# First image: the next pass's rows through the spare PSUM bank, and a tile's two halves of step sizes from two banks

**Profile.** The page is one execution under the profiler, slowest core; times in us unless marked ns, Lnnn a source line. Parts: engine busy times, 40 slices in busy tenths (PEclk is TensorE's granted clock), DMA queues, the critical chain, the costliest instruction groups (busy, mean ns, idle before and its releaser), DMA issues.

```text
span 4521.5 us, 26449 instructions
## 1 busy us (share of the span) xinstructions
PE 3552.3 (79%) x8960; PEld 1647.1 (36%) x9068; DVE 3293.0 (73%) x2096; ACT 2003.7 (44%) x2076; POOL 3081.6 (68%) x1423
## 2 busy tenths in 40 slices
PE   5655565467899998476999898376998986889999
PEld 2222222135434333145334343154343332644444
DVE  6898888989788787888788887898888886210000
ACT  2434344343565655354555555344655554211111
POOL 3787677788788887788788888798888886000000
PEclk8777777778799999677899999687999998989999
DMA  2111111101222222111222232101222221012222
GB/s 80 48 47 43 42 42 57 48 33 55 74 94 93 93 96 105 55 37 55 88 89 98 89 106 83 57 33 54 98 98 94 100 100 64 22 35 70 77 77 70
DMA packets 79295, 316.23 MB, mean 70 GB/s; under 512 B 9116, under 2 KB 16172, under 8 KB 79160
## 3 DMA queue, kind: packets, MB, share of 16 engines
q1 hardware_dynamic: 79160, 314.53, 20.2%
HBM read 306.57 MB, written 7.93 MB: 70 GB/s over the span
## 4 chain that ended last, share of the span: by engine, by line
PE 32%; DVE 28%; POOL 13%; ACT 13%; issue 12%; another core or an unknown queue 1%; DMA 0%; POOLq 0%; SPq 0%; DVEq 0%; ACTq 0%
DVE h L933 16%; PE ps L1434 10%; PE ps L1452 9%; POOL h L502 7%; POOL acc L518 6%; DVE dbu L918 6%; ACT ps L608 5%; PE ps L1182 3%; PE ps L1301 3%; ACT L608 2%; DVE dtu L909 2%; PE ps L1224 2%; ACT hid L727 1%; ACT L727 1%; PE ps L1333 1%
## 5 line engine op out<-in xcount | busy, mean ns | idle before, releaser
L502 POOL TENSOR_TENSOR h<-h,cbc 128x1024 f32<-128x1024 f32 (+1 forms) x768 | 1582.6, 2063 | 580.5 <-DVE h L933 578.4
L933 DVE TENSOR_TENSOR_SCAN h<-ps,dbu 128x1024 f32<-128x1024 f32 x768 | 1755.6, 2286 | 206.7 <-ACT ps L608 183.7
L608 ACT ACTIVATE ps<-dt,ch 128x1024 f32<-128x1024 f32 x768 | 858.8, 1118 | 1643.2 <-DVE h L933 1641.3
L518 POOL TENSOR_TENSOR acc<-acc,h 128x1024 f32<-128x1024 f32 x620 | 1465.3, 2376 | 146.4 <-DVE h L944 88.7
L1452 PE MATMUL ps<-hid,ring 128*128 128x512 f32 x2304 | 1087.5, 614 | 2.8 <-issue 1.2
L1434 PE MATMUL ps<-xln,ring 128*128 128x512 f32 x2304 | 1073.0, 610 | 14.1 <-DVE h L944 10.6
L918 DVE TENSOR_TENSOR dbu<-dtu,ps 128x1536 f32<-128x1536 f32 (+2 forms) x576 | 898.5, 1560 | 217.3 <-PE ps L1267 160.4
L1452 PEld LDWEIGHTS ps<-hid,ring 128*128 128x128 f32 x2304 | 448.6, 196 | 557.4 <-issue 530.4
L1434 PEld LDWEIGHTS ps<-xln,ring 128*128 128x128 f32 x2304 | 452.9, 197 | 537.2 <-issue 529.7
L1267 PE MATMUL ps<-bcs,sel 128*128 128x512 bf16 (+2 forms) x501 | 195.2, 390 | 341.6 <-DVE dbu L918 262.1
L727 ACT ACTIVATE hid<-ps,b_sb 128x512 f32<-128x512 f32 x384 | 253.4, 685 | 440.0 <-PE ps L1434 438.2
(11 more groups left out here) (129 smaller groups left out, 2235.8 us busy)
## 6 DMA issues: line engine op xcount, KB each, us to landing
ring<-in_wpk SPq DMA_DIRECT2D x192, 768.0 KB, 4.2
cbc<-c_rows SPq DMA_DIRECT2D x256, 512.0 KB, 3.7
spare<-in_x SPq DMA_DIRECT2D x7, 1536.0 KB, 8.2
out<-x SPq DMA_DIRECT2D x4, 1536.0 KB, 5.3
ring<-qk_rows SPq DMA_DIRECT2D x4, 576.0 KB, 6.0
ring<-in_wqkv SPq DMA_DIRECT2D x4, 576.0 KB, 7.1
tmp<-in_gmat SPq DMA_DIRECT2D x4, 448.0 KB, 4.0
u<-in_x SPq DMA_DIRECT2D x1, 1536.0 KB, 9.3
```

What stands on the lines that cost most here:

```text
L502: pool.tensor_tensor(h[:, j, first:], h[:, j, first:], cbc[:, n % 2, first:], ALU.mult).then_inc(hc_done, 1)
L518: pool.tensor_tensor(acc[:, j, :], so_far[:, j, :], h[:, j, :], ALU.add).then_inc(acc_done, count)
L608: act.activation(banks(DA, 2), dt[:, k % 2, j, :], ACT.Exp, scale=nega[:, j, n + k * N:n + k * N + 1]).then_inc(da_done, 1)
L933: dve.tensor_tensor_scan(rev(h[:, j, :], k), rev(banks(DA, 2), k), rev(dbu[:, n % 2, j, :], k), 0.0, ALU.mult, ALU.add).then_inc(scan_done, 1)
```

**Starting point.**

- time, median of 3 runs: 4522.96 us (4521.86 to 4524.62)
- profiled execution: 4523.6 us, span 4521.5 us
- mean granted TensorE clock: 0.867
- busy, share of the span: PE 79%, DVE 73%, POOL 68%, ACT 44%
- page, chain that ended last: PE 32%; DVE 28%; POOL 13%; ACT 13%; issue 12%
- L608 ACT ACTIVATE (decay, 128x1024): 1118 ns each
- L608 ACT ACT_TABLE_LOAD: x186, 1283 ns each
- L933 DVE scan (128x1024): 2286 ns each

**Computes.**

```
x_dbl = einsum("bkdl,kcd->bkcl", xs, x_proj_weight)     # per direction k: 12 + 16 + 16 rows
dts, Bs, Cs = x_dbl[:, :, :R], x_dbl[:, :, R:R+N], x_dbl[:, :, R+N:]
dts = einsum("bkrl,kdr->bkdl", dts, dt_projs_weight)
dt  = softplus(dts + dt_projs_bias)                     # "step sizes"
for l in positions:                                     # N = 16 states n for each channel d
    h[d,n] = h[d,n] * exp(dt[d,l] * A[d,n]) + dt[d,l] * u[d,l] * B[n,l]
    y[d,l] = sum_n h[d,n] * C[n,l]
...
t = t + attention(layernorm(t)); t = t + experts(layernorm(t))
```

**Change tried.** In the first image, the new rows of passes 1 to 3 and of the second image's first pass go through bank PO instead of RB, with two semaphores of their own (`first_full`, `first_free`). ScalarE copies them between its second and third decay of a state instead of after the third, and VectorE then takes the second input product before the third scan, as in other states. Of a tile's step sizes, the first half is put into PO and the second into RB, before the second third of the B row is broadcast, and ScalarE takes both between the second and third decay; before, both went through PO one after the other, on either side of the third decay. The copies of the split (`split_middle`, `split_last`) move behind the third decay, and `split_rest` on VectorE moves from state 8 to state 9. The other images keep their order.

```diff
--- before.py
+++ after.py
@@ -138,6 +138,8 @@
         acc_init = sem("acc_started")
         row_full = sem("row_bank_full")
         row_free = sem("row_bank_free")
+        first_full = sem("first_image_rows_full")
+        first_free = sem("first_image_rows_split")
         c_store = sem("c_rows_stored")
         c_full = [sem(f"c_row_loaded_{i}") for i in range(2)]
         split_step = sem("split_step")
@@ -272,6 +274,13 @@
         def sums_use(b, stat):
             return stat if is_int(b, 0) else x_use(b * K + (GN_K - K), SUM_N + stat)
 
+        def from_first(b, k):
+
+            return 0 < b * K + k <= K
+
+        def first_use(b, k, s):
+            return (b * K + k - 1) * NH + s
+
         def rows_at(b, k, n):
 
             return n - ROW_N if n - ROW_N in range(NH) and following(b, k) else None
@@ -292,7 +301,7 @@
             for k in range(K):
                 for n in range(N - 1):
                     order.append(("b", k, n + 1, 0))
-                    if rows_at(0, k, n) is not None or sums_at(0, k, n) is not None:
+                    if sums_at(0, k, n) is not None:
                         order.append(("x", k, n))
                     order += [("b", k, n + 1, 1), ("b", k, n + 1, 2)]
                 if k + 1 < K:
@@ -391,7 +400,10 @@
 
             def c_rows_store(b, k):
 
-                sp.wait_ge(row_free, rows_use(b, k, NH - 1) + 2)
+                if from_first(b, k):
+                    sp.wait_ge(first_free, first_use(b, k, NH - 1) + 1)
+                else:
+                    sp.wait_ge(row_free, rows_use(b, k, NH - 1) + 2)
                 sp.dma_start(c_rows[k % 2], xd[N:BC, :]).then_inc(c_store, 16)
 
             def c_row_load(b, k, n):
@@ -578,13 +590,20 @@
                 part = slice(s * HALF, (s + 1) * HALF)
                 if s == 0 and not first_of_all(b, k):
                     act.wait_ge(c_store, kk * 16)
-                act.wait_ge(row_full, rows_use(b, k, s) + 1)
-                act.activation(xd[:, part], banks(RB), ACT.Copy)
-                act.activation(bcs[:, k % 2, part], banks(RB), ACT.Copy).then_inc(split_step, 1)
+                if from_first(b, k):
+                    act.wait_ge(first_full, first_use(b, k, s) + 1)
+                else:
+                    act.wait_ge(row_full, rows_use(b, k, s) + 1)
+                rows = banks(PO if from_first(b, k) else RB)
+                act.activation(xd[:, part], rows, ACT.Copy)
+                act.activation(bcs[:, k % 2, part], rows, ACT.Copy).then_inc(split_step, 1)
 
             def split_middle(b, k):
 
-                act.wait_ge(row_free, rows_use(b, k, NH - 1) + 2)
+                if from_first(b, k):
+                    act.wait_ge(first_free, first_use(b, k, NH - 1) + 1)
+                else:
+                    act.wait_ge(row_free, rows_use(b, k, NH - 1) + 2)
                 act.activation(bcs[MID:, k % 2, :], rest[MID:, :], ACT.Copy).then_inc(split_step, 1)
 
             def split_last(b, k):
@@ -632,17 +651,22 @@
                     turn_image(b, n)
                 if not after:
                     return
+                if is_int(b, 0):
+                    if rows_at(b, k, n) is not None:
+                        copy_rows(*after, rows_at(b, k, n))
+                    if n - DT_N in range(CT):
+                        step_sizes(*after, n - DT_N, 0, PO)
+                        step_sizes(*after, n - DT_N, 1, RB)
+                    return
                 if n == DT_N:
                     split_middle(*after)
                 if n == DT_N + 1:
                     split_last(*after)
-                if n - DT_N in range(CT) and is_int(b, 0):
-                    step_sizes(*after, n - DT_N, 0, PO)
 
             def second_window(b, k, n):
 
                 after = following(b, k)
-                if rows_at(b, k, n) is not None:
+                if rows_at(b, k, n) is not None and not is_int(b, 0):
                     copy_rows(*after, rows_at(b, k, n))
                 if sums_at(b, k, n) == 0:
                     group_mean(b + 1)
@@ -652,8 +676,11 @@
                     fold(n - FOLD_N)
                 if not after:
                     return
-                if n - DT_N in range(CT) and is_int(b, 0):
-                    step_sizes(*after, n - DT_N, 1, PO)
+                if is_int(b, 0):
+                    if n == DT_N:
+                        split_middle(*after)
+                    if n == DT_N + 1:
+                        split_last(*after)
                 elif n - DT_N in range(CT) and k == 0:
                     step_sizes(*after, n - DT_N, 0, PH + 1)
                     step_sizes(*after, n - DT_N, 1, PY + 1)
@@ -895,8 +922,9 @@
 
                 part = slice(s * HALF, (s + 1) * HALF)
                 dve.wait_ge(split_step, (b * K + k) * SPLIT_STEPS + (s + 1))
-                dve.tensor_tensor(rest[:, part], banks(RB), bcs[:, k % 2, part], ALU.subtract
-                                  ).then_inc(row_free, 1)
+                first = from_first(b, k)
+                dve.tensor_tensor(rest[:, part], banks(PO if first else RB), bcs[:, k % 2, part], ALU.subtract
+                                  ).then_inc(first_free if first else row_free, 1)
 
             def split_rest(b, k):
 
@@ -967,7 +995,7 @@
                 scan(b, k, n, 1)
                 if after and last:
                     step_input(*after, 1)
-                if after and n == DT_N:
+                if after and n == (DT_N + 1 if is_int(b, 0) else DT_N):
                     split_rest(*after)
                 side(1)
                 first, new_rows = is_int(b, 0), rows_at(b, k, n)
@@ -975,17 +1003,14 @@
                     tensor_sums(True)
                 if first and new_rows is not None:
                     split_half(*after, new_rows)
-                elif first and not last:
+                if first and not last:
                     inputs(b, k, n + 1, 1)
                 outputs(b, k, n)
                 scan(b, k, n, 2)
                 if new_rows is not None and not first:
                     split_half(*after, new_rows)
                 if not last:
-                    if new_rows is not None or not first:
-                        inputs(b, k, n + 1, 1)
-                    if first:
-                        inputs(b, k, n + 1, 2)
+                    inputs(b, k, n + 1, 2 if first else 1)
                 elif after:
                     step_input(*after, 2)
                     for s in range(len(columns(after[0]))):
@@ -1211,11 +1236,19 @@
                     pe.wait_ge(u_ready, b * CT + CT)
                 if k == TURN:
                     pe.wait_ge(u_turn, b * (2 * CT) + 2 * CT)
-                pe.wait_ge(row_free, rows_use(b, k, s) + 1)
+                first = from_first(b, k)
+                if first and s == 0:
+                    pe.wait_ge(dt_read, dt_use(b * K + k, 0, 0))
+                    if first_use(b, k, 0) == 0:
+                        pe.wait_ge(qk_copy, CT)
+                elif first:
+                    pe.wait_ge(first_free, first_use(b, k, s))
+                else:
+                    pe.wait_ge(row_free, rows_use(b, k, s) + 1)
                 for j in range(CT):
-                    mm = pe.matmul(banks(RB), xpw_sb[:, j, k, :],
+                    mm = pe.matmul(banks(PO if first else RB), xpw_sb[:, j, k, :],
                                    u[:, j, s * HALF:(s + 1) * HALF], start=(j == 0), stop=(j == CT - 1))
-                mm.then_inc(row_full, 1)
+                mm.then_inc(first_full if first else row_full, 1)
 
             def step_half(b, k, j, s, bank):
 
@@ -1230,8 +1263,12 @@
                 if n - DT_N not in range(CT) or not after:
                     return
                 if is_int(b, 0):
-                    pe.wait_ge(dt_read, dt_use(after[0] * K + after[1], n - DT_N, s))
-                    step_half(*after, n - DT_N, s, PO)
+                    if s == 0:
+                        pe.wait_ge(first_free, first_use(*after, NH - 1) + 1)
+                        pe.wait_ge(dt_read, dt_use(after[0] * K + after[1], n - DT_N, 0))
+                    else:
+                        pe.wait_ge(row_free, b_use(b * K + k, n + 1, 1) + 1)
+                    step_half(*after, n - DT_N, s, (PO, RB)[s])
                 elif k == 0 and s == 0:
                     step_half(*after, n - DT_N, 0, PH + 1)
                     step_half(*after, n - DT_N, 1, PY + 1)
@@ -1537,6 +1574,7 @@
                     next_step(0, k, n, 0)
                     between(0, k, n)
                     next_step(0, k, n, 1)
+                    steps_read(0, k, n)
                     b_half(0, k, n + 1, 1)
                     if k == 0 and n - FOLD_N in range(CT):
                         fold(n - FOLD_N)
```

**Estimate beforehand.** The prediction took VectorE's scans and input products to set the first image's pace, with all its waits on the path. Rows 18 us plus step sizes 23 us made 41 us less, giving 4482 us, range 4471 to 4494.

**Outcome.** New time over old: 0.9907, so faster.

The kernel takes 4483.23 us (median of 4 runs, 4475.97 to 4483.78) against 4523.66 for the kernel before, run beside it; ratio 0.9907, 95% interval 0.989 to 0.9925. That is 40.4 us less. The profiled executions differ by 40.1 us of span.

The account below looks back on a forecast made before the run.

Parts of the forecast that it names:

- VectorE's waits in the first image set the pace, and all of it is on the path: First image: VectorE's scans and input products set the pace; its waits, 19.8 us and most of 59.8, lie on the path.
- The rows: First image, 8 states making new rows: earlier projection and copy leave 11.1 to 12.6 us a state, 2.3 less, 18 us.
- The step sizes: First image, 12 states making step sizes: halves side by side start the third scan about 8.4 us in, gaining 23 us.
- 2.0 less, x 12: First image: each of 12 states making step sizes falls from 13.88 to about 11.9 us, together given as 23 us.
- The table loads: ScalarE, states making step sizes: both halves take one load of 1.28 us and a return load of 1.28 before the third decay.
- The subtraction hides: VectorE, first image: the 1.22 us subtraction of the last rows, one state later, hides in the wait for the third scan.
- The slower ending, a clock held low: First image: denser TensorE work holds the clock at half; 64 states at 0.93 us more cost 60 us, 4542 us; slower 0.02.

**Why the time came out as predicted, and which terms did not.**

The main cause of the 40.4 us is that VectorE stands still for much less time in 20 states of the first image: the 8 that make the next pass's rows (6 and 7 of each pass) and the 12 that make its step sizes (8 to 10). The image went from 799.3 to 760.7 us, while VectorE was busy for 701 us of it in both kernels. Two independent parts make this. The new rows alone brought the kernel from 4523.2 to 4500.3 us, the step sizes alone to 4507.8; 22.9 and 15.4 us make 38.3 of the 40.4.

**VectorE's waits in the first image set the pace, and all of it is on the path: held.** The states that the change touches lost 41.1 us by the traces, the other states of that image took 2.5 more, and the span fell by 40.1. The three later images moved by 1.0 us in sum. The wait for a broadcast was read from 52 to 790 us only (59.8 us); over the image, which ends at 858.5, it was 63.5 us, and this changes nothing in the reading.

**The rows: right mechanism, too small a term.** The prediction had the new rows' matrix product start two to three us earlier in the spare bank and the copy come before the third decay. It put 2.3 us on each of 8 states, 18 us: it expected 11.1 us a state with no wait at full clock and up to 12.6 with 1.3 us of waiting left at half clock. These states took 14.1 us on the mean before, so 2.3 us is about the middle of the two. Measured: 11.15 us a state, 2.9 us less, 23.5 us in all; the product started 2.3 to 3.5 us earlier, and the wait for the copied rows fell from 19.8 to 1.1 us over the image. The size of the wait at half clock was right, but it came only once: in the fourth pass, TensorE had stood idle for 2.93 us, then made the first half of the rows in 5.49 us at a granted clock of 0.50 (1.2 GHz), VectorE waited 1.1 us for it, and that state took 12.1 us. In the other seven this work took 2.7 to 2.8 us, as at full clock (2.74 us at a granted 1.00), and VectorE did not wait. Why only one of the eight met the low clock was not followed; the new rows alone gave 88.0 us for the eight, against 89.2 with the whole change, so the step sizes did not bring it.

**Bank and order: each needs the other.** The prediction named the spare bank and the earlier copy together and did not say that each is worthless without the other. Before, the rows were done at 340.42 us in one such state, and the decay that the copy stood behind at 340.98. With the order changed but the rows still in the shared bank, the kernel took 4524.6 us: TensorE waits for the first product to empty the bank, and the copy comes too late. With the bank changed but the old order, it took 4522.8 us: the rows are ready at 339.59 us, and ScalarE copies them only behind the third decay, at 340.86. Each removes one of two waits that end at almost the same moment; only together do they bring 23 us. The Trainium skill, page "PSUM — Partial Sum Buffer", section "Summary: rules for kernel authors", advises a different bank for reading PSUM while a matmul runs. The change does so for the new rows; here the different bank by itself changed no time, and it paid only with the reader's earlier place.

**The step sizes: too large a term; the failed step is "2.0 less, x 12".** That product is 24 and was written as 23; measured were 17.6 us in the traces. The mechanism held: before, the second broadcast stood behind a half that waited for ScalarE, and the third scan started 10.22 us into the first two states and 9.14 into the third; after, it starts at 8.49 in eleven of the twelve, where 8.4 was forecast. The length after was forecast well too (11.9, measured 12.02 in nearly all twelve). The length before was taken from one state, as 13.88 us, for all three. The first two took 13.76 on the mean and gained 1.74 each; the third took 12.95 and gained only 0.91. The difference between them is a copy of the split. The new rows are kept as a bf16 value and two remainders, and ScalarE copies each remainder in 1.05 us; before, these copies stood ahead of the softplus, in the first two states only. The prediction put the whole gain down to the halves side by side and did not name this copy. With the two copies put back ahead of the softplus, and the 1.22 us subtraction back where it was, the kernel took 4491.6 us, 8.4 more than the whole change; so about half of this part comes from moving a copy, and half from putting the two halves side by side.

**The table loads: counted and priced rightly, but they are not the whole limit.** The first image's loads for softplus fell from 24 to 12, each 1.28 us. The trips to the softplus table that fell away stood behind the third decay and were over 0.28 us before the next decay could start; by the trace, then, their going saved no time by itself. What remains in such a state is a chain of ScalarE: second decay, load, two halves (1.27 us), load, third decay. With an exp in place of the softplus, so without any load there, the kernel took 4472.9 us and these states 11.4 us: taking 2.56 us out of that chain shortens a state by 0.6 us, and then VectorE waits up to 0.86 us for a broadcast row.

**The subtraction hides: held.** The state that received the 1.22 us subtraction of the last rows takes 12.02 us, like the one without it.

**The slower ending, a clock held low: did not come.** The granted clock over the first image was 0.77 before and 0.78 after. The 44 other states took 2.5 us more in all, where this ending asked for 0.93 us in each; why they took more was not followed.

The total, 4482 predicted and 4483.2 measured, is so close by luck, because the two misses cancel: 18 for 23.5, 23 for 17.6.

**What to carry to other kernels.**

When an engine waits for data that pass through two gates, a shared bank and a place in another engine's order, look at when each opens; if they open at almost the same moment (here 0.56 us apart), moving one may show nothing in the kernel's time and moving both a great deal. Before multiplying one state's gain by a count, read the length of each kind of state before: one with an extra 1.05 us copy is not the one without. And when the next user waits for what comes behind a switch of table, put ahead of the switch nothing that can as well stand behind (here eight copies of 1.05 us cost 8.4 us).

**What the runs showed of the hardware.**

A table load took 1.28 us, and the work on either side of it followed within 0.03 us: in state 10 of the second pass after, the second decay ends at 359.17, the load runs from 359.18 to 360.46 and the softplus starts at 360.48. A round trip to another table and back therefore costs 2.6 us of ScalarE.

The Trainium skill, page "ScalarE: Activation LUTs", section "What ACT_TABLE_LOAD costs", gives 1283 ns for the load, which the trace has, and about 1380 ns more for a drain, 2.66 us for every switch. The trace shows no such drain here, and the measurement decides. By the page's sum, an estimate, a round trip would take 5.3 us, and these states would not have fallen to 12.02 us.

The length of a state with step sizes does not follow TensorE's clock: 12.02 us at a granted 0.72 and at 0.86 alike. Nor did the granted clock rise or fall as a whole when the same TensorE work was packed into 38.6 us less; it stayed at 0.77 to 0.78. The product that makes half of the rows took 5.49 us at a granted 0.50 and 2.74 us at 1.00.
